# A fused linear-attention and channel-mixing layer: norm products in quarters of the array, a shifted start and a split last output

## The edit

In pass B, from tile 1 on, the norm products of a tile are written as 64 x 64 blocks, four to each pair of chunks, that stand in the four quarters of the array; they are issued in two groups, behind key chunks 0 and 4. Their halves land in two banks of a pair (2 and 3, or 6 and 7), partly with the heads' halves exchanged, so ScalarE takes four logarithms of 64 partitions each and one exponential over 1024 columns, and VectorE multiplies a pair at a time. The key chunks use banks 4, 5, 0 and 1. At the start the first transposed tile is asked for when the fifth weight piece has landed, and ScalarE evicts the two bias rows and takes the statistics of subtile 3. At the end outputs 0 and 1 of the last tile come ahead of the last `f_of`, each of the last two subtiles has a root of its own, and the last output is made and stored in halves. The stores of the row scales are issued at other steps.

```diff
                 return stgC, sem["wstC"], 16 * (n // 2 - 3)
             return boB[:, :], sem["wstB"], 16 * 9
+
+        def rslot(i, c):
+
+            return rcp[c // 2 % 2 if i > 0 else 0][:, c % 2, :]
+
+        def n_end(i):
+
+            return 8 + 16 * i
+
+        def p_end(i, p):
+
+            return 8 + 4 * (i - 1) + p + 1
+
+        def n_bank(p, y):
+
+            return bank((2, 6)[p % 2] + y)
+
+        def k_bank(i, c):
+
+            if i == NT - 1:
+                return bank(4 + c % 4)
+            return bank((4, 5, 0, 1, 4, 5, 4, 5)[c])
...
                     if c < 2:
-                        pe.wait_ge(sem["qr"], 8 * (i + 1) + 6 + 2 * c)
+                        pe.wait_ge(sem["qr"], 8 * (i + 1) + 7 + c)
+                    elif c < 4:
+                        if i == 0:
+                            pe.wait_ge(sem["ye"], 3)
+                        else:
+                            pe.wait_ge(sem["fe"], 4 * (i - 1) + 3)
                     else:
-                        pe.wait_ge(sem["nl"], 8 * (i + 1) + c - 1)
-                elif c >= 3:
-                    pe.wait_ge(sem["kr"], 8 * i + c - 2)
+                        pe.wait_ge(sem["kr"], 8 * i + (1, 2, 5, 6)[c - 4])
+                elif c >= 4:
+                    pe.wait_ge(sem["kr"], 8 * i + c - 3)
+                elif c >= 2:
+                    pe.wait_ge(sem["nl"], n_end(i))
                 else:
-                    pe.wait_ge(sem["nl"], 8 * (i + 1))
                     pe.wait_ge(sem["kr"], 8 * i)
-                b = 4 + (2 * c + 2) % 3
...
-                if c == 0:
-                    pe.wait_ge(sem["qr"], 8 * i + 7)
+            def n_b(i, g):
+
+                pe.wait_ge(sem["qr"], 8 * i + (6 if g == 0 else 8))
+                if g == 1:
+                    pe.wait_ge(sem["nl"], n_end(i - 1) + 8)
                 else:
-                    pe.wait_ge(sem["kr"], 8 * (i - 1) + c)
-                n_chunk(i, c, 4 + (2 * c + 3) % 3)
+                    pe.wait_ge(sem["nl"], n_end(i - 1))
+                    if i == 1:
+                        pe.wait_ge(sem["ye"], 4)
+                    else:
+                        pe.wait_ge(sem["fe"], 4 * (i - 1))
+                for p in (2 * g, 2 * g + 1):
+                    for y in range(2):
+                        rs = slice(64 * y, 64 * y + 64)
+                        for h in range(2):
+                            c = 2 * p + (h ^ y)
+                            ins = pe.matmul(
+                                n_bank(p, y)[64 * h:64 * h + 64, :],
+                                ksbd[rs, c, rs], qn[rs, c, :],
+                                start=True, stop=True)
+                    ins.then_inc(sem["pn"], 1)
 
             def r_b(i, s):
...
+                if s == 1 and i + 1 < NT:
+                    pe.wait_ge(sem["nl"], n_end(i + 1) - 4)
...
-                    if i + 1 < NT:
-                        n_b(i + 1, c)
+                    if i + 1 < NT and c in (0, 4):
+                        n_b(i + 1, c // 4)
...
             fold_out(7, WP)
-            for h in range(2):
-                v.wait_ge(sem["b1"], h + 1)
-                v.tensor_scalar(bkB[:, 512 * h:512 * h + 512],
-                                bank(bank_no("B1", h)), EPS, None,
-                                OP.add).then_inc(sem["b1e"], 1)
-            for u in range(4):
+            for u in range(3):
                 x_stat(u)
                 x_mean(u)
...
-                                       rcp[:, c % 2, :], OP.add, OP.mult
+                                       rslot(0, c), OP.add, OP.mult
                                        ).then_inc(sem["qn"], 1)
+
+            def q_pair(i, p):
+                v.wait_ge(sem["rcp"], 8 * i + 2 * p + 2)
+                v.wait_ge(sem["pn"], p_end(i, p))
+                v.scalar_tensor_tensor(qn[:, 2 * p:2 * p + 2, :],
+                                       qn[:, 2 * p:2 * p + 2, :], EPS,
+                                       rcp[p % 2], OP.add, OP.mult
+                                       ).then_inc(sem["qn"], 2)
...
-            for s in range(NSUB):
-                f_of(NT - 1, s)
-                if s % 2 == 1:
-                    out_of(NT - 1, s - 1)
-                    out_of(NT - 1, s)
+            def out_last(half):
+
+                n = NU - 1
+                sl = slice(512 * half, 512 * half + 512)
+                v.wait_ge(sem["rsf"], NU // 2 + 1)
+                v.scalar_tensor_tensor(YF[:, 1, sl], YF[:, 1, sl],
+                                       rsf[:, n:n + 1], xslot(n)[:, sl],
+                                       OP.mult, OP.add
+                                       ).then_inc(sem["os"], 1)
+
+            f_of(NT - 1, 0)
+            f_of(NT - 1, 1)
+            f_of(NT - 1, 2)
+            out_of(NT - 1, 0)
+            out_of(NT - 1, 1)
+            f_of(NT - 1, 3)
+            out_of(NT - 1, 2)
+            out_last(0)
+            out_last(1)
 
...
+                sc.activation(bkB[:, 512 * h:512 * h + 512],
+                              bank(bank_no("B1", h)), AF.Identity,
+                              bias=epsc[:, 0:1]).then_inc(sem["b1e"], 1)
+            x_stat(3)
             x_rstd(0)
             for u in range(4):
...
+                sc.activation(rslot(0, c), rslot(0, c), AF.Exp,
                               scale=-1.0).then_inc(sem["rcp"], 1)
+
+            def n_bias():
+
+                for y in range(2):
+                    for h in range(2):
+                        k = h ^ y
+                        sc.activation(cX[64 * h:64 * h + 64, y:NCH:2],
+                                      cB[64 * y:64 * y + 64, k:NCH:2],
+                                      AF.Copy).then_inc(sem["cX"], 1)
+
+            def n_quad(i, p):
+
+                sc.wait_ge(sem["pn"], p_end(i, p))
+                if p == 0:
+                    sc.wait_ge(sem["dd"], 4 * i)
+                    if i == 1:
+                        sc.wait_ge(sem["cX"], 4)
+                sc.wait_ge(sem["qn"], 8 * i + max(2 * p - 2, 0))
+                for c in (2 * p, 2 * p + 1):
+                    for y in range(2):
+                        h = (c % 2) ^ y
+                        hs = slice(64 * h, 64 * h + 64)
+                        sc.activation(rslot(i, c)[64 * y:64 * y + 64, :],
+                                      n_bank(p, y)[hs, :], AF.Ln,
+                                      bias=cX[hs, 2 * p + y:2 * p + y + 1]
+                                      ).then_inc(sem["nl"], 1)
+                sc.wait_ge(sem["nl"], n_end(i - 1) + 4 * p + 4)
+                both = rcp[p % 2].rearrange("p n t -> p (n t)")
+                sc.activation(both, both, AF.Exp, scale=-1.0
+                              ).then_inc(sem["rcp"], 2)
 
             for c in range(3):
...
-            for s in range(NSUB):
-                sq_f(NT - 1, s)
-                if s % 2 == 1:
-                    rstd_f(NT - 1, s // 2)
+            def rstd_one(n):
+
+                sl = slice(n, n + 1)
+                k = NU // 2 + n - (NU - 2)
+                sc.wait_ge(sem["sqf"], n + 1)
+                sc.activation(rsf[:, sl], ssf[:, sl], AF.Ln,
+                              scale=1.0 / D, bias=lneps[:, 0:1]
+                              ).then_inc(sem["lnf"], 1)
+                sc.wait_ge(sem["lnf"], k)
+                sc.activation(rsf[:, sl], rsf[:, sl], AF.Exp,
+                              scale=-0.5).then_inc(sem["rsf"], 1)
+
+            sq_f(NT - 1, 0)
+            sq_f(NT - 1, 1)
+            rstd_f(NT - 1, 0)
+            sq_f(NT - 1, 2)
+            rstd_one(NU - 2)
+            sq_f(NT - 1, 3)
+            rstd_one(NU - 1)
 
 
...
 
-            xt_load(0, XT[0], "xt0")
             g.wait_ge(sem["mset"], 1)
             g.memset(kac, 0.0).then_inc(sem["kz"], 1)
+            g.wait_ge(sem["wst4"], 16)
+            xt_load(0, XT[0], "xt0")
             g.wait_ge(sem["wst7"], 16)
...
                             x_load(NU + 4 * (i + 1) + s)
-            for s in range(NSUB):
+            for s in range(NSUB - 1):
                 store(NT - 1, s)
+            for half in range(2):
+                sl = slice(512 * half, 512 * half + 512)
+                sy.wait_ge(sem["os"], NU + half)
+                sy.dma_start(osv[:, NU - 1, sl], YF[:, 1, sl]
+                             ).then_inc(sem["st1"], 16)
             for k in range(4):
-                sy.wait_ge(sem["st%d" % k], 16 * NT)
+                sy.wait_ge(sem["st%d" % k], 16 * NT + (16 if k == 1 else 0))
 
         block = e(nc.Block())
```

More of the change, by code:

```diff
@@ L162, in build_program @@
         cB = e(nc.sbuf_tensor("cB", [128, NCH], F32))
+        cX = e(nc.sbuf_tensor("cX", [128, NCH], F32))
         lneps = e(nc.sbuf_tensor("lneps", [128, 1], F32))
+        epsc = e(nc.sbuf_tensor("epsc", [128, 1], F32))
         wneg = e(nc.sbuf_tensor("wneg", [128, 32], F32))
@@ L224, in build_program @@
         h2tok = RKB.rearrange("p (n d) -> p n d", n=2)
```

(108 more changed lines are left out.)

7 lines of the change are left out of this document (4 added, 3 removed), and 2 rows, old and new, of the table SEMS.

## The computation

```python
def attn(x):                          # 16 heads of 64; per core S = 8192, D = 1024
    q, k, v = heads(x @ Wq + bq), heads(x @ Wk + bk), heads(x @ Wv + bv)
    qp = relu(einsum('bhsd,hdf->bhsf', q, rw)) + EPS
    kp = relu(einsum('bhsd,hdf->bhsf', k, rw)) + EPS
    kv = einsum('bhsf,bhsd->bhfd', kp, v)
    qkv = einsum('bhsf,bhfd->bhsd', qp, kv)
    norm = einsum('bhsf,bhf->bhs', qp, kp.sum(axis=2))
    return merge(qkv / (norm[..., None] + EPS)) @ Wo + bo

def ffn(x):
    x_prev = shift_right_by_one(x)
    xr = mu_r * x + (1 - mu_r) * x_prev
    xk = mu_k * x + (1 - mu_k) * x_prev
    r = sigmoid(xr @ W_r.T)
    return r * (square(relu(xk @ W_k.T)) @ W_v.T)

x = x + layernorm(attn(layernorm(x)))
x = x + layernorm(ffn(layernorm(x)))
```

## Baseline

| | |
|---|---|
| measured, median of 3 | 1651.03 us |
| the profiled execution, its own time | 1651.01 us |
| its span on the slowest core | 1649.5 us |
| spans of the eight cores | 1642.8 to 1649.5 us |
| TensorE busy | 1601.2 us (97%) |
| VectorE busy | 1125.2 us (68%) |
| ScalarE busy | 862.9 us (52%) |
| GpSimd busy | 334.4 us (20%) |
| chain that ended last | TensorE 89%, DMA 4%, VectorE 3%, ScalarE 2%, issue 2% |

### One profiled run, no edit

One profiled execution on the slowest core, in us unless ns is written; L12 is line 12 of the kernel. 1 busy time (PEld: TensorE's weight loads), 2 busy tenths in 40 slices (PEclk: granted clock), 3 DMA queues, 4 the chain that ended last, 5 costly groups with the idle time before them and its releaser, 6 DMA issues.

```text
span 1649.5 us, 25749 instructions; the slowest of 8 cores (1642.8 to 1649.5 us)
## 1 busy us (share of the span) xinstructions
PE 1601.2 (97%) x7676; PEld 743.3 (45%) x7676; DVE 1125.2 (68%) x1770; ACT 862.9 (52%) x1503; POOL 334.4 (20%) x286
## 2 busy tenths in 40 slices
PE   4999999999999999999999999999999999999996
PEld 2444444444444544444444444444444444444452
DVE  5867776777557675867657685675867657685683
ACT  3532222221106575766657575665766657575664
POOL 1534333333452202020120202202020120202000
PEclk9999999999999999999999999999999999999998
DMA  9896556655858424242342324414242342324212
GB/s 241 226 132 175 91 114 181 131 155 134 93 87 164 67 33 132 52 134 67 94 135 52 122 39 135 121 41 133 52 132 64 99 134 52 121 40 128 88 41 103
DMA packets 123384, 178.68 MB, mean 108 GB/s; under 512 B 81008, under 2 KB 81008, under 8 KB 123248
## 3 DMA queue, kind: packets, MB, share of 16 engines
q1 hardware_dynamic: 101280, 134.52, 27.6%
q0 software_dynamic: 13712, 42.47, 16.8%
q10 hardware_dynamic: 8256, 0.03, 0.3%
HBM read 168.58 MB, written 33.59 MB: 123 GB/s over the span
## 4 chain that ended last, share of the span: by engine, by line
PE 89%; DMA 4%; DVE 3%; ACT 2%; issue 2%; SPq 0%; DVEq 0%; ACTq 0%
PE PS L316 38%; PE PS L440 13%; PE PS L593 12%; PE PS L347 11%; PE PS L333 11%; DMA RX<-x 3%; PE PS L447 2%; PE PS L585 1%; DMA RST<-wkT 1%; DVE bst L679 1%; ACT junk L1253 0%; ACT junk L1239 0%; DVE RV L978 0%; PE PS L306 0%; DMA RT<-RKB 0%
## 5 line engine op out<-in xcount | busy, mean ns | idle before, releaser
L333 PE MATMUL PS<-RW,RT 128*128 128x512 bf16 x1024 | 242.5, 382 | 0.1
L316 PE MATMUL PS<-RST,RV 128*128 128x512 bf16 x1024 | 223.6, 379 | 1.6 <-DVE RV L987 1.6
L316 PE MATMUL PS<-RWC,RW 128*128 128x512 bf16 x1024 | 223.8, 379 | 0.9 <-DVE RYF L936 0.9
L905 DVE TENSOR_TENSOR RYF<-PS,boB 128x1024 f32<-128x1024 f32 x64 | 78.4, 1225 | 209.5 <-PE PS L316 207.7
L316 PE MATMUL PS<-RWO,RT 128*128 128x512 bf16 x1008 | 220.2, 379 | 0.0
L593 PE MATMUL PS<-RV,RST 128*128 128x512 bf16 x896 | 211.7, 379 | 0.0
L440 PE MATMUL PS<-RT,RWQ 128*128 128x512 bf16 x960 | 210.8, 379 | 0.9 <-DVE RV L748 0.9
L1385 POOL TENSOR_TENSOR RKA<-RKA,RYF 128x512 f32<-128x512 f32 x128 | 148.0, 1157 | 252.7 <-DVE RYF L733 250.6
L1400 POOL TENSOR_TENSOR RT<-RT,rB 128x1024 bf16<-128x1024 bf16 x60 | 126.3, 2130 | 304.2 <-DVE RYF L958 281.9
L316 PEld LDWEIGHTS PS<-RST,RV 128*128 128x128 bf16 x1024 | 100.1, 98 | 122.3 <-issue 2.0
L316 PEld LDWEIGHTS PS<-RWC,RW 128*128 128x128 bf16 x1024 | 100.1, 98 | 122.0 <-issue 1.4
(11 more groups left out here) (133 smaller groups left out, 2039.8 us busy)
## 6 DMA issues: line engine op xcount, KB each, us to landing
RX<-x SPq DMA_DIRECT2D x128, 512.0 KB, 8.3
out<-RYF SPq DMA_DIRECT2D x64, 512.0 KB, 6.4
RT<-xt POOLq DMA_DIRECT2D x62, 512.0 KB, 7.8
RST<-wkT SPq DMA_DIRECT2D x8, 512.0 KB, 17.4
rB<-rsd SPq DMA_DIRECT2D x16, 256.0 KB, 3.2
boB<-wo SPq DMA_DIRECT2D x5, 512.0 KB, 3.3
boB<-wqT SPq DMA_DIRECT2D x4, 512.0 KB, 7.1
RWO<-wqT SPq DMA_DIRECT2D x4, 512.0 KB, 18.1
```

Source lines behind the costliest of these rows:

```text
L316: ins = pe.matmul(p[:, half * 512:(half + 1) * 512], lhs(kd), rhs(kd, half), start=(kd == 0), stop=(kd == NCH - 1))
L333: ins = pe.matmul(p, XT[j % 3][:, kd, i * 128:(i + 1) * 128], WP[:, kd, sl], start=(kd == 0), stop=(kd == NCH - 1))
L905: v.tensor_tensor(YF[:, s % 2, :], pair(s % 2), boB[:, :], OP.add).then_inc(sem["ye"], 1)
```

## Measured

Run time went down by 1.0%.

The changed kernel takes 1635.61 us (median of 4 runs, 1635.39 to 1636.76) against 1652.35 us for the kernel before (4 runs beside it, 1649.72 to 1657.46). The ratio is 0.9896, 95% interval 0.9871 to 0.9922: faster by 1.0%, 16.7 us. Experiments 1 to 4 ran on one chip and 5 and 6 on another, where cores 4 and 5 had a lower granted clock in pass B (0.989 against 0.998) and lost some 10 us there in the profiled executions, so for these two kernels the spans of the other six cores are read. Each experiment's ratio is to the kernel before on its own chip, which took 1655.7 us on the first (22 runs) and 1652.3 on the second (5 runs); its median core took 1645.5 us on both, but its slowest core lay further behind on the first.

What follows compares the result with a forecast made beforehand. From 122 us on TensorE was taken as busy almost without a gap, so only its own work counts in steady tiles. Gains of 3 + 2 + 3.5 = 8.5 us, a little more if switches overlap, gave 1641.5 us, range 1634 to 1649.

Steps and rivals of the forecast that it cites:

- Quarters side by side: Steady tiles on TensorE: if a pair's four quarters run side by side, four passes of 0.22 us, 0.87 a tile.
- Price of changing over: Steady tiles on TensorE: four changes between whole array and quarters, 0.16 us each to empty the array, 0.65 a tile.
- ScalarE: Steady tiles: four half-height logarithms a pair, some 5 us more a tile, ending before the first sigmoid is due, no wait.
- Start: Before 122 us: VectorE gives up bias rows and one subtile's statistics, weight pieces land sooner; 2 us gained at most.
- End: Last outputs: one product earlier 1.2 us, one output alone 1.2, last store in halves about 1; 3.5 us gained.
- changes that overlap: Switches between whole array and quarters in steady tiles: a little more than the summed 8.5 us if they overlap.

Runs made afterwards that it cites:

- Experiments 1 to 4: Changed kernel with, in turn: norm products whole again, 1644.2 us; quarters in four groups, 1643.0 us; start as before, 1643.9 us; end as before, 1640.8 us.
- 5 and 6: Changed kernel with the start as before but row scales stored at the new steps, 1642.5 us; changed kernel with only row scales at the old steps, 1641.4 us.

## Review

### Why the prediction was right in its direction and range, and 5.9 us too high

Against 1652.35 us for the kernel before, the changed kernel took 1635.6, a gain of 16.7 us; forecast were 1641.5 us, within 1634 to 1649. The gain has four parts, and the largest is the norm products in quarters of the array, 6.0 us: with the products whole again, in the same groups and banks, pass B, from its first query chunk to the last tile's first key chunk, took 1100.2 us against 1094.2. The order, roots and halved store of the end gave 4.2 us. Another 2.9 us of pass B came with the new banks and order, 2.3 of them in the first tile. The last 3.4 us or so are the slowest core's smaller distance from the typical one.

- **Quarters side by side: right.** Adding a set of four 64 x 64 products to a group lengthened it by 0.217 us, the time of one whole product.
- **Price of changing over: mis-sized.** The forecast took 0.16 us, the latency of a product beyond its pitch, for each of four changes in a tile, 0.65 us, which left 0.2 us a tile and 3 us in all. With the quarters in four groups instead of two, a group's price beyond its passes came out as 0.23 us there and back, 0.46 a tile. The gain is 1.73 (eight whole products) - 0.87 (four passes) - 0.46 = 0.40 us a tile, 6.0 us in 15, twice the forecast.
- **ScalarE: right in what it costs.** It was to do some 5 us more a tile, end before the first sigmoid was due, and keep nobody waiting. It does 4.5 more, as four half-height logarithms take 2.81 us where two whole ones took 1.38. The first sigmoid slips by 0.6 us (4.35 us after the gate product begins, before 3.77), but TensorE does not wait for it: the key stage with quarters, 15.14 us, is 13.81 of key products and 1.33 of quarters with their changes.
- **First tile: missed.** The forecast had looked at the steady tile alone. In the first tile TensorE had waited twice for VectorE, 0.64 and 1.60 us. With key chunks in four banks, and two evictions moved behind the work that the gate product waits for, both waits are gone, and its key stage went from 18.26 to 15.92 us even with whole products. Which of the two did it was not run apart.
- **Start: wrong.** It was to give 2 us to every core, through less work on VectorE's chain. The typical core gained nothing: the weights were folded 7 us earlier, but the transposed tile came no sooner (TensorE began on it at 31.17 us against 31.47), and the subtile that ScalarE had taken over landed late, so that ScalarE waited 13.17 us for it and VectorE 7.44 us for its root. Measured over all cores the first query chunk moved from 486.4 to 486.2 us. The first transposed tile asked for later and ScalarE's share of the statistics, which were to bring the 2 us, cost the typical core 1.0 to 1.5 us; the later stores of the row scales, to which the forecast gave no price, paid 1.2 to 1.6 us back. (These are median cores compared across two chips, on both of which the kernel before had a median core of 1645.5 us.)
- **Slowest core: not looked at**, although the spans before ran from 1642.8 to 1649.5 us. With the whole start put back the slowest core was 9.7 us behind the median; on the same chip it was 2.0 to 5.3 us behind in three kernels with the new start. A store of row scales at 83 us had held x loads up for 28.8 us against 5.3; such slow loads are on every core, but only on some does TensorE run out of work. The longest such wait was 6.9 us, and behind it the granted clock was 0.50 of full speed for 3.5 us. That the forecast's 2 us for the start are near the 3.4 us that came from the slowest core is luck.
- **End: right in kind, 0.7 us too small.** Forecast 3.5, measured 4.2 with the end put back alone (13.8 against 9.6 us after the last product). On the slowest cores the last product's eviction begins 1.15 us sooner after TensorE's end (forecast 1.2), the output takes 1.07 us less (1.2), and what follows it 0.6 less (about 1). The term left out is a queue on ScalarE: the statistics of the subtile before no longer stand in front of the last one's, and from that eviction to the last output it is 4.85 us where it was 6.34.
- **The sum.** The terms give 8.5 us, that is 1642.5; the forecast took one more microsecond for changes that overlap, for which it had no row.

The terms add up: the typical core's span went from 1645.5 to 1632.2 us, 13.3 us, of which 6.0, 2.9 and 4.2 make 13.1. The other 3.4 of the 16.7 us are the slowest core's smaller distance. Shown is that the new start as a whole lessens this distance (with whole norm products not in every run: two of seven had 9.0 and 10.5 us), and that the store's place decides how long the x loads take. Open is how much of the distance the store's place closes alone. With the start put back but the store later it was 1.5 us, with the new start and the store at its old place 2.9, and in the kernel before 3.9, all on one chip, in three to five runs each with ranges that overlap.

### What to carry to other kernels

When the metric is the slowest core, compare the cores' spans and ask where they part before counting microseconds on one of them; a load that lands in 29 us where others take 5 points to what shares the DMA engines with it, and a store of a few bytes a packet can be that. Small products on block-diagonal matrices are worth putting into quarters of the array if they are issued in few groups, since each group pays for going over and back once: in two groups a tile they took 1.33 us against 1.73 for the whole products, in four groups 1.79, which is a loss. And look at the first and last rounds of a pipeline apart from the steady one, as a new order can take waits away there that the steady tile never had.

### What the runs showed of the hardware

Four 64 x 64 products in the four quarters take 0.217 us for 512 columns, the same as one 128 x 128 product (0.2158); a change to quarters and back costs 0.23 us together, less than the 0.33 that twice the extra latency of a product would make.

A store of 8 KB in 2064 packets from ScalarE's queue took 24.3 us and slowed 512 KB loads on SyncE's queue from 5 to 7 us to 20 to 33 us, at a moved rate of 91 GB/s from 83 to 100 us with the DMA engines counted as fully busy (kernel before, core 7). In the Trainium skill, "DMA: Bandwidth & Descriptors", section "Issuing engines are not separate DMA queues", transfers started by different engines run on the same 16 DMA engines and interleave; the trace agrees, as loads issued by SyncE slowed while a store issued by ScalarE ran. What the slow loads cost differs from core to core in one execution: their median ran from 23.2 to 28.8 us over the eight cores of the kernel before, and TensorE's waits between 60 and 470 us from none to 3.9 us.

TensorE's granted clock fell behind such a wait: with the start put back, one core's TensorE stood still for 6.93 us, was then granted 0.50 of full speed from 112.5 to 116 us and 0.77 to 118, and had 1.00 again from 118 to 120 us.
